# A new layout for the staged queries and keys: rows interleaved by copy, whole-row writes, eight key reads a row

## The chip, the cores and the metric

The kernel runs on one core of a Trainium2 chip, in one launch. The metric is device time in microseconds (us). TensorE (PE) multiplies, VectorE (DVE) and ScalarE (ACT) work element by element, GpSimd (POOL) does element work from SBUF, and SyncE (SP) computes nothing here: it issues DMAs, one after the other, in the order in which they are written. 16 DMA engines carry them out.

## The reference

One transformer layer over 64 sequences of 128 tokens and width 256: gated cross-attention with 16 heads of 16 columns (causal), then a gated feed-forward net of width 1024.

```python
x = x + tanh(g_xattn[0]) * xattn(layernorm(x), ctx, ctx, Wq, Wk, Wv, Wo, bo)
x = x + tanh(g_ffn[0]) * ffn(layernorm(x), w1_w, w1_s, w2_w, w2_s, h1_w, h1_s, h2_w, h2_s, w3_w, w3_s)

# xattn: qh, kh, vh = q @ Wq, k @ Wk, v @ Wv for each of 16 heads
scores = einsum('bhsd,bhtd->bhst', qh, kh) / sqrt(16), causal
out    = einsum('bhst,bhtd->bhsd', softmax(scores), vh); out @ Wo.T + bo
# ffn
h = silu(x @ w1.T * w1_s) * (x @ w2.T * w2_s)
h = gelu(h @ h1.T * h1_s); h = gelu(h @ h2.T * h2_s); h @ w3.T * w3_s
```

## The kernel before

A block is two sequences (`ROWS = 2`, called rows here), so there are 32 blocks. The program is a prologue (`PROLOGUE`, block 0's attention, while the feed-forward weights are loaded in 11 chunks of 1 MB and rounded by ACT and tested by DVE), then a loop whose body (`ORDER`) does the feed-forward of block n-1 and the attention of block n, and begins block n+1. The two strings are lists of steps; every engine walks the same list and takes the steps that are its own. A `+` on a step means that it is for the next block. So the order on each queue is fixed by hand, and engines meet by semaphores only.

Queries and keys are kept to high precision by splitting each number into a high part (ACT writes it) and a low part (DVE writes it), in `q_parts` and `k_parts`. A score needs all four products of a query part with a key part. To get them in one matmul, the 16 head columns are laid out four times over the partitions: 16 columns x 2 query parts x 2 key parts are 64 partitions, half an array, and the two halves (`e` = 0, 1) hold two heads. `q4` holds this layout for the queries (the stationary operand). `k4` holds the keys, with a slot for each half `e`; the other half of a slot is zero, set once at the start (line 446). The head columns must change partition, so they travel through HBM:

* steps `kw`, `qw` (`write_parts`, line 331) write the parts to `k_saved`, `q_saved`: one DMA of 512 KB each a block;
* steps `kr.r`, `qr.r` (`place_parts`, line 342) read them back for row r: four DMAs of 128 KB each for keys and for queries, for each of the two rows. All are issued by SP.

PE's step `S.t` (`scores`, line 932) makes the scores of four heads, t = 0 to 3 of row 0 and 4 to 7 of row 1. `S.0` waits for all DMAs of row 0 (`q_placed[0]`, `k_placed[0]`), `S.4` for those of row 1. In the loop's order SP issues near the end of the body, for the next block, `kr.0`, `qr.0`, `qr.1`, then the residual load `lr` (`xres`, which waits for DVE's `x1`), and after the jump back `kr.1`, the loads `lc` (`cT`) and `lx` (`x_in`), and then the first transpose `D.0` of the probabilities (`pT`, line 367). PE issues `S.0` for the next block near the end of the body, and `S.4` early in the following one.

The time "to landing" of a DMA is from the start of its issue on SP to the last of its semaphore's sixteen increments.

Of the kernel before, what the change touches and what calls it, by code (L numbers as in the profile page):

```python
# [11 lines left out]
F32 = mybir.dt.float32  # L12
F32R = mybir.dt.float32r
# [5 lines left out]
P = 128  # L19
ROWS = 2  # L20
# [39 lines left out]
def program(nc, x, xT_in, cT_in, gains, attn_w, bo, w_all, scale_cols, w3s, out):  # L60
# [5 lines left out]
    KE = E // P  # L66
    KF = F // P
    NQ = ROWS * H // 4
    QROW = H // 4
# [16 lines left out]
    HALF = P // 2  # L86
# [3 lines left out]
    with ExitStack() as ctx:  # L90
        def sb(name, shape, dt=F32):
            return ctx.enter_context(nc.sbuf_tensor(name, shape, dt))
# [4 lines left out]
        def sem(name):  # L97
            return ctx.enter_context(nc.semaphore(name))
# [32 lines left out]
        COPIES = 4  # L131
        q_parts = sb("q_parts", [P, 2, ROWS, KE, P], F32R)
        k_parts = sb("k_parts", [P, 2, ROWS, KE, P], F32R)
        q4 = sb("q4", [P, ROWS, QROW, KE, P], F32R)
        k4 = sb("k4", [P, ROWS, 2, QROW, KE, P], F32R)
        q_saved = nc.dram_tensor("q_saved", [2, ROWS, P, KE * P], F32, kind="Internal").ap()
        k_saved = nc.dram_tensor("k_saved", [2, ROWS, P, KE * P], F32, kind="Internal").ap()
        vs = sb("vs", [P, ROWS, H, VCOLS], BF16)
        v_rest = sb("v_rest", [P, ROWS, E])
        PSLOTS = 4  # L140
# [68 lines left out]
        q_placed = [sem("q_placed0"), sem("q_placed1")]  # L209
        k_placed = [sem("k_placed0"), sem("k_placed1")]  # L210
# [35 lines left out]
        def wait(eng, s, value):  # L246

            if not isinstance(value, int) or value > 0:
                eng.wait_ge(s, value)
# [55 lines left out]
        def _(sp):  # L305
            def hold(s, value):
                if not isinstance(value, int) or value > 0:
                    sp.wait_ge(s, value)
                    sp.sem_inc(sp_waited)
# [21 lines left out]
            def write_parts(n, kind):  # L331

                parts, saved = (q_parts, q_saved) if kind == "qw" else (k_parts, k_saved)
                hold(*((q_hi_ready, KE * n + KE) if kind == "qw" else (k_hi_ready, n + 1)))
                hold(*((q_lo_ready, KE * n + KE) if kind == "qw" else (k_lo_ready, n + 1)))
                for placed in q_placed if kind == "qw" else k_placed:
                    hold(placed, 16 * COPIES * n)
                sp.dma_start(saved.rearrange("a r p x -> p (a r) x"),
                             parts[:].rearrange("p a r m t -> p (a r) (m t)").bitcast(F32))\
                    .then_inc(q_written if kind == "qw" else k_written, 16)  # L340

            def place_parts(n, kind, row):

                if kind == "kr" and isinstance(n, int) and n == 0 and row == 0:
                    sp.wait_ge(keys_cleared, 1)
                hold(q_written if kind == "qr" else k_written, 16 * n + 16)
                for ready in scores_ready:
                    hold(ready, NQ // 2 * n + QROW // 2 * (row - 1))
                for e in range(2):
                    for copy in range(2):  # L350
                        at = e * HALF + copy * HALF // 2
                        if kind == "qr":
                            src = q_saved[:, row, e * HALF:(e + 1) * HALF].rearrange("a (d j) x -> d a (j x)", j=QROW)
                            sp.dma_start(q4[at:at + HALF // 2, row].rearrange("p j m t -> p (j m t)").bitcast(F32), src)\
                                .then_inc(q_placed[row], 16)
                        else:
                            src = k_saved[copy, row, e * HALF:(e + 1) * HALF].rearrange("(d j) x -> d (j x)", j=QROW)
                            sp.dma_start(k4[at:at + HALF // 2, row, e].rearrange("p j m t -> p (j m t)").bitcast(F32),
                                         src.unsqueeze(1).broadcast_to([HALF // QROW, 2, QROW * KE * P]))\
                                .then_inc(k_placed[row], 16)  # L360

            def transpose_probs(n, t):

# [17 lines left out]
            def body(n, ffn_on=True, attn=True, next_head=True, weights=False):  # L381
                for kind, k, ahead in table(n):
                    blk = n + ahead
                    here = next_head if ahead else attn
                    if kind == "lx" and here and not (isinstance(blk, int) and blk == 0):
                        load_x(blk)
                    if kind == "lt" and here and not (isinstance(blk, int) and blk == 0):
                        load_xT(blk)
                    if kind == "lr" and here:
                        load_residual(blk)  # L390
                    if kind == "lc" and here and not (isinstance(blk, int) and blk == 0):
                        load_c(blk)
                    if kind in ("qw", "kw") and here:
                        write_parts(blk, kind)
                    if kind in ("qr", "kr") and here:
                        place_parts(blk, kind, k)
                    if kind == "D" and here:
                        transpose_probs(blk, k)
                    if kind == "mv" and ffn_on:
                        move_x1(n - 1)  # L400
                    if kind == "sy" and not (isinstance(n, int) and n < 2):
                        store(n - 2)
# [8 lines left out]
            with sp.If(sp.value_load(flag[0:1, 0:1]) > 0):  # L411
                sp.wait_ge(chunk_rounded, CHUNKS)
                sp.wait_ge(chunk_tested, CHUNKS)
                for i in range(CHUNKS, 2 * CHUNKS):
                    slot, use = i % STAGES, i // STAGES
                    at = i % CHUNKS * CHUNK
# [484 lines left out]
        def _(pe):  # L901
# [30 lines left out]
            def scores(n, t):  # L932

                row, j = t // QROW, t % QROW
                wait(pe, masked_ready, n * NQ + t - 1)
                if j == 0:
                    wait(pe, q_placed[row], 16 * COPIES * (n + 1))
                    wait(pe, k_placed[row], 16 * COPIES * (n + 1))
                for m in range(KE):
                    last = pe.matmul(s_bank[t % SBANKS][:, m * TOK:(m + 1) * TOK].rearrange("p (e t) -> p e t", e=2),  # L940
                                     q4[:, row, j, m], k4[:, row, :, j, m], start=True, stop=True)
                last.then_inc(scores_ready[t % SBANKS], 1)

            def probs_values(n, t):
# [15 lines left out]
            def run(general, first):  # L960
# [17 lines left out]
                def body(n, ffn_on=True, attn=True, next_head=True, weights=False):  # L978
# [8 lines left out]
                    for kind, k, ahead in table(n):  # L987
# [38 lines left out]
                        if kind == "S" and here:  # L1026
                            scores(blk, k)
# [89 lines left out]
```

## Time and profile before

| | before |
|---|---|
| median of 3 runs | 1812.17 us (1812.05 to 1812.89) |
| the profiled execution's own time | 1812.89 us |
| its span, first to last instruction | 1811.1 us |
| busy: PE, PE weight load, DVE, ACT, POOL | 1725.6, 1477.4, 1411.4, 1318.3, 1078.0 us |
| mean granted clock of TensorE | 0.981 |
| DMA queue of SP | 219.23 MB, its packets fill 47.2% of 16 engines' span |
| one loop pass, from one `kr.1` to the next | about 54 us |

Busy times overlap, since the engines work side by side. The span is cut by the page into 40 slices of 45 us: PE is busy for nine tenths or more of all but the first and the last, and the granted clock of TensorE is below full only in the first two and a little beyond the end of the work. The DMA engines are busy nine and seven tenths of the first two slices, and four to five tenths of the rest. A DMA instruction in the rows of SP has as its duration the time in which SP is issuing it, not the time in which the data moves.

### The profile page before, as it was taken

Reading aid. Unit: us, or ns where it says so; the run is one execution under the profiler, and the core shown is the slowest. Engines: PE = TensorE matmul, PEld = TensorE weight load, DVE = VectorE, ACT = ScalarE, POOL = GpSimd, SP = SyncE. Lnnn points to the kernel's source line nnn. Section 1 sums busy time; section 2 is a strip of 40 time slices with the busy share of each in tenths; the row PEclk is TensorE's granted clock in tenths of the full one; section 3 lists DMA queues with packets and bytes.
Section 4 is the critical chain, followed back from the end, with each engine's and each line's share of the span. In section 5 each row is a group of like instructions: output and inputs, shape, how many; then the busy total and the mean of one; then the engine's idle time right before and its main releaser. Section 6 shows DMA issues by size and latency. Waiting matters only on the chain.

```text
span 1811.1 us, 39669 instructions
## 1 busy us (share of the span) xinstructions
PE 1725.6 (95%) x11014; PEld 1477.4 (82%) x11014; DVE 1411.4 (78%) x3059; ACT 1318.3 (73%) x3014; POOL 1078.0 (60%) x1389
## 2 busy tenths in 40 slices
PE   3399999999999999999999999999999999999998
PEld 2288888888888888888888888888888888888876
DVE  4778887777888778888778888777888777788774
ACT  3477777778777777777778777778777777877774
POOL 2566656566656566565566665556665656665652
PEclk7599999999999999999999999999999999999999
DMA  9744555544455444454544454544454544445420
GB/s 286 219 118 116 135 127 145 132 114 116 121 138 132 133 121 115 117 145 122 137 121 117 112 145 122 143 121 118 110 139 125 145 125 117 115 126 129 126 59 7
DMA packets 370971, 231.38 MB, mean 128 GB/s; under 512 B 283136, under 2 KB 340736, under 8 KB 369408
## 3 DMA queue, kind: packets, MB, share of 16 engines
q1 hardware_dynamic: 368784, 219.23, 47.2%
q10 hardware_dynamic: 2160, 11.81, 1.9%
q8 instruction: 13, 0.21, 0.0%
q14 instruction: 14, 0.11, 0.0%
HBM read 113.53 MB, written 41.94 MB: 86 GB/s over the span
## 4 chain that ended last, share of the span: by engine, by line
PE 84%; DVE 7%; issue 4%; DMA 2%; POOL 1%; ACT 1%; DVEq 0%; SPq 0%; POOLq 0%; ACTq 0%
PE ffn L965 65%; PE work L905 12%; PE pv L956 3%; PE s_bank L940 3%; DVE negmax L613 2%; DMA pT<-p_parts 1%; PE work L1045 1%; DVE probs L605 1%; DVE y L715 1%; DVE x2T_lo L743 1%; DVE exp_bias L615 1%; DVE ha L653 1%; DVE x2n L738 0%; POOL p_parts L465 0%; DMA aw<-in_attn_w 0%
## 5 line engine op out<-in xcount | busy, mean ns | idle before, releaser
L965 PE MATMUL ffn<-hb,W 128*128 128x512 f32 x2048 | 510.4, 399 | 1.2 <-POOL hb L502 1.2
L965 PE MATMUL ffn<-ha,W 128*128 128x512 f32 x2048 | 477.8, 393 | 0.9 <-POOL ha L497 0.9
L965 PEld LDWEIGHTS ffn<-ha,W 128*128 128x128 f32 x2048 | 382.0, 188 | 83.8 <-POOL ha L497 2.1
L647 DVE TENSOR_REDUCE full<-ffn 128x256 f32<-128x512 f32 x512 | 344.5, 686 | 121.6 <-PE ffn L965 89.2
L965 PEld LDWEIGHTS ffn<-hb,W 128*128 128x128 f32 x2048 | 375.6, 188 | 76.9 <-POOL hb L502 2.1
L810 ACT ACTIVATE probs<-probs,exp_bias 128x128 f32<-128x128 f32 x1024 | 324.3, 391 | 84.1 <-DVE exp_bias L615 82.6
L465 POOL TENSOR_TENSOR p_parts<-probs,p_parts 128x512 f16<-128x512 f32 x256 | 301.1, 1176 | 20.5
L463 POOL CAST p_parts<-probs 128x512 f16<-128x512 f32 x256 | 159.5, 623 | 184.9 <-ACT probs L810 169.8
L965 PE MATMUL ffn<-x2T_hi,W 128*128 128x256 f32 x1024 | 253.6, 287 | 11.5 <-DVE x2T_lo L743 7.4
L828 ACT ACTIVATE full<-full,cols 128x256 f32<-128x256 f32 x512 | 253.5, 495 | 0.0
L605 DVE SCALAR_TENSOR_TENSOR probs<-s_bank,rstd,causal 128x512 f32<-128x512 f32 x256 | 190.6, 745 | 79.7 <-PE s_bank L940 79.1
L965 PE MATMUL ffn<-x2T_lo,W 128*128 128x256 f32 x1024 | 247.4, 280 | 0.0
L502 POOL TENSOR_TENSOR hb<-full,hb 128x256 fp32r<-128x256 f32 x256 | 188.7, 737 | 77.8 <-ACT full L828 68.4
L965 PEld LDWEIGHTS ffn<-x2T_hi,W 128*128 128x128 f32 x1024 | 193.1, 189 | 22.6 <-DVE x2T_lo L743 13.0
L827 ACT ACTIVATE ha<-full,cols 128x256 fp32r<-128x256 f32 x256 | 129.3, 505 | 107.0 <-DVE full L647 106.6
L497 POOL TENSOR_TENSOR ha<-full,ha 128x256 fp32r<-128x256 f32 x256 | 184.3, 737 | 24.0 <-ACT ha L842 19.7
L965 PEld LDWEIGHTS ffn<-x2T_lo,W 128*128 128x128 f32 x1024 | 193.3, 189 | 0.0
L613 DVE TENSOR_REDUCE negmax<-probs 128x4 f32<-128x512 f32 x256 | 173.6, 678 | 2.2
L965 PE MATMUL ffn<-W,ha 128*128 128x256 f32 x1024 | 146.5, 288 | 6.1 <-DVE full L647 6.1
L827 ACT ACTIVATE hb<-full,cols 128x256 fp32r<-128x256 f32 x256 | 128.1, 500 | 25.1 <-DVE full L647 24.3
L965 PEld LDWEIGHTS ffn<-W,ha 128*128 128x128 f32 x1024 | 128.2, 189 | 18.8 <-issue 16.7
L851 ACT ACTIVATE full<-ffn,half_s 128x256 f32<-128x256 f32 x256 | 119.5, 467 | 27.8 <-POOL ha L497 20.9
(81 smaller groups left out, 2416.9 us busy)
## 6 DMA issues: line engine op xcount, KB each, us to landing
k<-k_saved SPq DMA_DIRECT2D x256, 128.0 KB, 2.7
q<-q_saved SPq DMA_DIRECT2D x256, 128.0 KB, 2.7
k_saved<-k_parts SPq DMA_DIRECT2D x32, 512.0 KB, 3.0
q_saved<-q_parts SPq DMA_DIRECT2D x32, 512.0 KB, 3.0
wnat<-in_ffn_w ACTq DMA_DIRECT2D x11, 1024.0 KB, 7.3
xT<-in_x_T SPq DMA_DIRECT2D x32, 256.0 KB, 2.9
cT<-in_ctx_T SPq DMA_DIRECT2D x32, 256.0 KB, 2.8
x_in<-in_x SPq DMA_DIRECT2D x32, 256.0 KB, 2.9
```

Source lines behind the costliest of these rows:

```text
L463: pool.tensor_copy(p_parts[:, t % 2, 0], probs[:, t % PSLOTS]).then_inc(p_hi_ready, 1)
L465: pool.tensor_tensor(p_parts[:, t % 2, 1], probs[:, t % PSLOTS], p_parts[:, t % 2, 0], ALU.subtract)\
L497: pool.tensor_tensor(ha_lo[:, k], full[:, k % 4], ha_hi[:, k], ALU.subtract)\
L502: pool.tensor_tensor(hb_lo[:, k], full[:, k % 4], hb_hi[:, k], ALU.subtract)\
L605: dve.scalar_tensor_tensor(probs[:, slot], s_bank[t % SBANKS][:].rearrange("p (h t) -> p h t", h=4), rstd[:, t // QROW:t // QROW + 1], cau ...
L613: dve.tensor_reduce(negmax[:, slot], probs[:, slot], AX_X, ALU.max, negate=True).then_inc(max_ready, 1)
L647: dve.tensor_reduce(full[:, m % 4], src[:].rearrange("p (a t) -> p t a", a=2), AX_X, ALU.add).then_inc(done, 1)
L810: last = act.activation(probs[:, slot, h], probs[:, slot, h], ACT.Exp, bias=exp_bias[:, slot, h:h + 1])
L827: act.activation(hi[:, m], f, ACT.Gelu, scale=scales[:, m:m + 1]).then_inc(hi_sem, 1)
L828: act.activation(f, f, ACT.Gelu, scale=scales[:, m:m + 1]).then_inc(hi_sem, 1)
L905: last = pe.matmul(dst, lhsT(kt), rhs(kt), start=kt == 0, stop=kt == KE - 1)
L965: return pe.matmul(dst, w, h, **flags)
```

## The change

The scratch tensors get the partition as their outermost dimension, so that a partition's whole 4 KB (2 parts x 2 rows x 1 KB) is one run, and a write is 128 runs of 4 KB where it was 512 runs of 1 KB. In `q4` and `k4` the four copies of a head column are put on neighbouring partitions, where each copy had a range of its own: copy c of column i of a half is on partition 4i + c. A read therefore takes every fourth partition and moves runs of 1 KB where they were 4 KB. Queries keep four DMAs a row, each over 32 partitions from end to end of the array. A key DMA had copied one source part twice by a stride of zero; now each copy and each half is a DMA of its own, 16 partitions and 64 KB, eight a row. `k4` swaps the dimensions `e` and `j`, which changes the distance between the two slots that a matmul reads and not their number. The bytes that are moved stay the same.

```diff
-        k4 = sb("k4", [P, ROWS, 2, QROW, KE, P], F32R)
-        q_saved = nc.dram_tensor("q_saved", [2, ROWS, P, KE * P], F32, kind="Internal").ap()
-        k_saved = nc.dram_tensor("k_saved", [2, ROWS, P, KE * P], F32, kind="Internal").ap()
+        k4 = sb("k4", [P, ROWS, QROW, 2, KE, P], F32R)
+        q_saved = nc.dram_tensor("q_saved", [P, 2, ROWS, KE * P], F32, kind="Internal").ap()
+        k_saved = nc.dram_tensor("k_saved", [P, 2, ROWS, KE * P], F32, kind="Internal").ap()
...
-                sp.dma_start(saved.rearrange("a r p x -> p (a r) x"),
-                             parts[:].rearrange("p a r m t -> p (a r) (m t)").bitcast(F32))\
+                sp.dma_start(saved.rearrange("p a r x -> p (a r x)"),
+                             parts[:].rearrange("p a r m t -> p (a r m t)").bitcast(F32))\
...
-                for e in range(2):
-                    for copy in range(2):
-                        at = e * HALF + copy * HALF // 2
-                        if kind == "qr":
-                            src = q_saved[:, row, e * HALF:(e + 1) * HALF].rearrange("a (d j) x -> d a (j x)", j=QROW)
-                            sp.dma_start(q4[at:at + HALF // 2, row].rearrange("p j m t -> p (j m t)").bitcast(F32), src)\
-                                .then_inc(q_placed[row], 16)
-                        else:
-                            src = k_saved[copy, row, e * HALF:(e + 1) * HALF].rearrange("(d j) x -> d (j x)", j=QROW)
-                            sp.dma_start(k4[at:at + HALF // 2, row, e].rearrange("p j m t -> p (j m t)").bitcast(F32),
-                                         src.unsqueeze(1).broadcast_to([HALF // QROW, 2, QROW * KE * P]))\
-                                .then_inc(k_placed[row], 16)
+                for copy in range(COPIES):
+                    if kind == "qr":
+                        sp.dma_start(q4[copy:P:COPIES, row].rearrange("p j m t -> p j (m t)").bitcast(F32),
+                                     q_saved[:, copy % 2, row].rearrange("(p j) x -> p j x", j=QROW))\
+                            .then_inc(q_placed[row], 16)
+                    else:
+                        for e in range(2):
+                            sp.dma_start(k4[e * HALF + copy:(e + 1) * HALF:COPIES, row, :, e]
+                                         .rearrange("p j m t -> p j (m t)").bitcast(F32),
+                                         k_saved[e * HALF:(e + 1) * HALF, copy // 2, row]
+                                         .rearrange("(p j) x -> p j x", j=QROW)).then_inc(k_placed[row], 16)
...
-                    wait(pe, k_placed[row], 16 * COPIES * (n + 1))
+                    wait(pe, k_placed[row], 16 * COPIES * 2 * (n + 1))
...
-                                     q4[:, row, j, m], k4[:, row, :, j, m], start=True, stop=True)
+                                     q4[:, row, j, m], k4[:, row, j, :, m], start=True, stop=True)
```

SP's queue at the end of the loop body and from the jump to its end, before (`k` and `q` are `k4` and `q4`; the shape is that of the DMA as the instruction carries it):

```order
L358 DMA k<-k_saved 32x1x1024 [waits scores_ready0,scores_ready1]
L358 DMA k<-k_saved 32x1x1024 x3
L354 DMA q<-q_saved 32x1x1024 [waits q_written,scores_ready0,scores_ready1]
L354 DMA q<-q_saved 32x1x1024 x3
L354 DMA q<-q_saved 32x1x1024 [waits q_written,scores_ready0,scores_ready1]
L354 DMA q<-q_saved 32x1x1024 x3
L324 DMA xres<-in_x 128x2x256 [waits x1_ready]
```

The same place of the same queue now:

```order
L356 DMA k<-k_saved 16x4x256 [waits scores_ready0,scores_ready1]
L356 DMA k<-k_saved 16x4x256 x7
L351 DMA q<-q_saved 32x4x256 [waits q_written,scores_ready0,scores_ready1]
L351 DMA q<-q_saved 32x4x256 x3
L351 DMA q<-q_saved 32x4x256 [waits q_written,scores_ready0,scores_ready1]
L351 DMA q<-q_saved 32x4x256 x3
L324 DMA xres<-in_x 128x2x256 [waits x1_ready]
```

Four more DMAs of keys stand ahead of the eight of queries, and each is of another shape.

SP's queue at the top of the loop body before, with the names of the loads after the keys:

```order
L358 DMA k<-k_saved 32x1x1024 [waits scores_ready0,scores_ready1]
L358 DMA k<-k_saved 32x1x1024 x3
L308 REGISTER_ALU
L329 ISA [waits v_ready]
L329 DMA cT<-in_ctx_T 128x512
```

And now:

```order
L356 DMA k<-k_saved 16x4x256 [waits scores_ready0,scores_ready1]
L356 DMA k<-k_saved 16x4x256 x7
L308 REGISTER_ALU
L329 ISA [waits v_ready]
L329 DMA cT<-in_ctx_T 128x512
```

Here too four DMAs more stand ahead of `cT`, `x_in` and the first transpose. No other step moved, on this or on another engine.

## Rows read from the trace of the kernel before

**Rows 1.** The page: its span, and the shares of the chain by engine.

```profile
span 1811.1 us, 39669 instructions
...
PE 84%; DVE 7%; issue 4%; DMA 2%; POOL 1%; ACT 1%; DVEq 0%; SPq 0%; POOLq 0%; ACTq 0%
```

**Rows 2.** PE's waits from 400 to 1600 us: total, times, longest, all us.

```profile
PE ffn L965 <- DVE x2T_lo L743: 6.1, 22, 0.4
PE ffn L965 <- DVE full L647: 4.1, 23, 0.2
PE ffn L965 <- DVE y L715: 2.5, 12, 0.3
PE s_bank L940 <- DVE probs L605: 0.6, 3, 0.2
```

**Rows 3.** The chain that ended last, in the prologue: start, us.

```profile
15.92 3.28 DMA k_saved<-k_parts
...
23.92 6.54 DMA q<-q_saved
...
40.76 10.44 DMA pT<-p_parts
```

**Rows 4.** SP's timeline in one loop pass: start, duration us, DMAs issued.

```profile
939.74 2.50 SPq L358 DMA_DIRECT2D k<-k_saved  x4
942.50 5.16 SPq L354 DMA_DIRECT2D q<-q_saved  x8
949.00 0.41 SPq L324 DMA_DIRECT2D xres<-in_x  x1
950.12 2.46 SPq L358 DMA_DIRECT2D k<-k_saved  x4
...
957.51 1.29 SPq L367 DMA_TRANSPOSE pT<-p_parts  x1
```

**Rows 5.** PE's weight loads for S.0 and S.4 in that pass.

```profile
949.32 0.30 PEld L940 LDWEIGHTS s_bank<-k,q 128*128 128x128 f32 x2
...
957.58 0.30 PEld L940 LDWEIGHTS s_bank<-k,q 128*128 128x128 f32 x2
```

**Rows 6.** DMA issues from 939 to 953 us: size, median us to landing.

```profile
k<-k_saved SPq DMA_DIRECT2D x8, 128.0 KB, 2.8
q<-q_saved SPq DMA_DIRECT2D x8, 128.0 KB, 2.7
```

**Rows 7.** Groups by line from 400 to 1600 us: count, busy us, mean ns, idle before.

```profile
L965 PE MATMUL ffn<-x2T_lo,W 128*128 128x256 f32 x704 | 169.4, 279 | 0.0
...
L940 PE MATMUL s_bank<-k,q 128*128 128x256 f32 x354 | 73.8, 300 | 0.6 <-DVE probs L605 0.6
```

**Rows 8.** Issue durations by tile over the whole span, ns min/median/max.

```profile
L358 SPq DMA_DIRECT2D k<-k_saved x256: 544/592/955, 19.3 to 1707.3; - x128
L338 SPq DMA_DIRECT2D k_saved<-k_parts x32: 375/391/392, 15.9 to 1674.1; - x32
L329 SPq DMA_DIRECT2D cT<-in_ctx_T x32: 352/352/511, 1.7 to 1654.5; - x32
```

**Rows 9.** DMA from 936 to 937 us: packets of 1 KB only.

```profile
DMA packets 339, 0.35 MB, mean 346 GB/s; under 512 B 1, under 2 KB 339, under 8 KB 339
...
q1 hardware_dynamic: 339, 0.35, 101.3%
```

**Rows 10.** DMA from 943 to 948 us: placing packets of 4 KB.

```profile
DMA packets 363, 0.99 MB, mean 198 GB/s; under 512 B 122, under 2 KB 122, under 8 KB 363
...
q1 hardware_dynamic: 363, 0.99, 71.7%
```

**Rows 11.** Busy by stretch in the prologue; last columns: PE clock, DMA share, GB/s.

```profile
26.00:30.00 4.00, 0.00 (x0) 0.00 (x0) 0.00 (x0) 0.00 (x0) 0.00 (x0) 0.50 1.05 231
```

**Rows 12.** SP's timeline at the start of the program.

```profile
1.22 0.42 SPq L405 DMA_DIRECT2D aw<-in_attn_w  x1
1.69 0.44 SPq L329 DMA_DIRECT2D cT<-in_ctx_T  x1
```

More of the change, by code:

```diff
@@ L336, in write_parts @@
                 for placed in q_placed if kind == "qw" else k_placed:
-                    hold(placed, 16 * COPIES * n)
-                sp.dma_start(saved.rearrange("a r p x -> p (a r) x"),
-                             parts[:].rearrange("p a r m t -> p (a r) (m t)").bitcast(F32))\
+                    hold(placed, 16 * COPIES * (1 if kind == "qw" else 2) * n)
+                sp.dma_start(saved.rearrange("p a r x -> p (a r x)"),
+                             parts[:].rearrange("p a r m t -> p (a r m t)").bitcast(F32))\
                     .then_inc(q_written if kind == "qw" else k_written, 16)
```

## The prediction

> **What bounds the kernel now.** I read the page first. Of the chain that ended last, 84% is PE and 2% DMA [rows 1]: the reader should see a kernel that pays for what delays PE and for little else. Next, PE's waits from 400 to 1600 us, some 22 loop passes: together they are 13.3 us, 0.6 us a pass, and none of them ends with a DMA [rows 2]. So in the loop the placing of queries and keys is hidden, and the questions are by how much, and whether the change uses that up. The one stretch where it isn't hidden is the prologue: the chain passes through the write of the keys (3.28 us), the landing of the last query read (6.54 us), and later a transpose that takes 10.44 us to land [rows 3].
>
> The slack in the loop comes from SP's timeline beside PE's. SP issues the four key reads of row 0 from 939.74, the eight query reads (both rows) from 942.50, the residual at 949.00, the four key reads of row 1 from 950.12 [rows 4]. The distance from one read to the next, the pitch, is 2.50 us plus a gap of 0.04 over four, 0.635 us; a new step costs SP another 0.22. The last query read of row 0 thus starts at 942.50 + 3 x 0.635 = 944.4 and lands 2.7 us later [rows 6], at 947.1; S.0 loads its weights at 949.32 [rows 5]. Slack 2.2 us. The last key read of row 1 starts at 950.12 + 3 x 0.635 = 952.0 and lands at 954.8 with its 2.8 us [rows 6]; S.4 comes at 957.58 [rows 5]. Slack 2.8 us. SP stands still for 1.3 us ahead of the residual, and has but two short loads between the end of the key reads (952.58) and the transpose at 957.51 [rows 4].
>
> **The change part by part.** *The matmuls.* Their number and shape stay; `k4` is read as two runs of 128 columns 1 KB apart, where it was 4 KB. A score matmul takes 300 ns in the mean, one of 256 columns in a single run 279 [rows 7]. That bounds the price of a distance: 21 ns x 512 = 11 us, to be won or lost. I take 0: the score matmuls come in pairs between other work, so that the first of a pair explains the difference as well, and both distances are jumps between the same two runs.
>
> *The write.* 128 runs of 4 KB for 512 of 1 KB. SP issues it in 0.39 us [rows 8]. In a stretch with 1 KB packets alone, 339 packets fill 101.3% of 16 engines for 1 us [rows 9]: 16 x 1.013 / 339 = 48 ns each, so a write takes 32 x 48 ns = 1.5 us of each engine, and if the bytes set the pace, 8 packets of 4 KB take the same 1.5. At the 237 ns that a 4 KB packet takes below it would be 1.9. It is on the path once, in the prologue: 0 us, within 0.4 either way.
>
> *Packets of the reads.* From 943 to 948 us the placing packets of 4 KB move 198 GB/s at a share of 71.7% [rows 10], 276 GB/s when busy: 4096 B x 16 / 276 GB/s = 237 ns a packet. Four packets of 1 KB at 48 ns are 192. So the DMA time of a read need not grow by the cut into 1 KB, and may fall. In the prologue, from 26 to 30 us, the engines are full (1.05) at only 231 GB/s [rows 11]: 4096 x 16 / 220 = 298 ns a packet, against 192. Block 0's 512 read packets of 4 KB would free up to 512 x (298 - 192) / 16 = 3.4 us, half of it ahead of S.0, whose query landing is on the chain [rows 3], the rest ahead of the transposes. Should only a single packet's overhead count, the gain is 0; if 1 KB packets fared as badly as the old ones in that stretch, 298 / 4 = 75 ns, it is 0 too. The bounds are 0 and -3.4 us; I take -1.5, near the middle, since the key reads and the query reads change in different ways. The Trainium skill, on the page "SBUF — State Buffer", section "Door 1: The DMA port swizzle", says that DMA bandwidth depends on how many of the 16 ports the partitions reach, and that partitions 32 apart share one. By it the old 32 neighbouring partitions reach 8 ports; every fourth of 128 reaches all 16, every fourth of 64, as in a key read, still 8. The rows agree in direction: 237 and 298 ns against 4 x 48 in the write, which covers all partitions.
>
> *Issue on SP, the term that decides.* A key row needs 8 issues where it was 4, a query row 4 as before: 8 more a block. How long SP issues one of the new shape stands in no row. The nearest are the old reads, 0.59 us and a pitch of 0.635 [rows 4, 8]; the write, 0.39, and `cT`, 0.35 [rows 8]; and two transfers issued back to back at the start of the program, each with source and destination of one shape, 1.69 - 1.22 = 0.47 us apart [rows 12]. The number of runs doesn't decide: the write has 512 and is issued in two thirds of the time of a read with 32. What sets the old reads apart is that their source is 16 x 2 runs and their destination 32. The new ones have the same shape on both sides, like the write. So I take 0.47 and keep 0.635 as the other end.
>
> With 0.47: keys of row 0 from 939.74 to 943.5, queries from 943.7, the last of row 0 at 945.1, landed at 947.8, ahead of S.0 by 1.5 us. `qr.1` ends at 947.7, still ahead of the residual, which does not move. Keys of row 1: last issue at 950.12 + 7 x 0.47 = 953.4, landed at 956.2, ahead of S.4 by 1.4 us. The two loads are out 2 us before the transpose. The loop pays 0.
>
> Sum, against the profiled execution's own time of 1812.89 us (its span of 1811.1 [rows 1] and 1.8 around it): loop 0, matmuls 0, write 0, prologue -1.5, so 1811.4. That execution lies 0.72 us above the median of the runs, which gives **1810.7 us**.
>
> **Rivals.** *SP's queue becomes the bound (slower).* If the new reads keep the old pitch of 0.635, the last query read of row 0 starts at 939.74 + 11 x 0.635 + 0.22 = 946.9 and lands at 949.6: S.0 late by 0.3. `qr.1` ends at 950.3, so the residual is pushed to 950.4 and, with the same 1.12 us from it to the next key read, `kr.1` begins at 951.5, its last read starts at 956.0 and lands at 958.7 (the 2.7 of the quicker kind): S.4 late by 1.1 us in all, 0.3 of it already paid. 30 passes of 1.1 us are 33 us: **1844 us**. It decides from the pitch at which the slack is gone: for S.0 (949.32 - 939.74 - 0.22 - 2.7) / 11 = 0.60, for S.4, with 16 + 7 pitches in a row, (957.58 - 939.74 - 0.44 - 0.1 - 1.12 - 2.7) / 23 = 0.59. For it: all 512 old reads have that pitch. Against it: the write, of 1 KB runs and equal shapes, at 0.39. The Trainium skill's page "DMA: Bandwidth & Descriptors", section "Rules for kernel authors", speaks on this side: transfers under 64 KB are mostly overhead, and small ones should be joined, where the change cuts key reads from 128 to 64 KB. By that rule eight reads cost nearly what eight of the old ones did, which is this rival. The trace has no read of 64 KB.
>
> *The issue grows with the runs (slower still).* At 0.8 us, say, SP needs another 23 x 0.165 = 3.8 us a pass: 1844 + 114 = 1958 us. The write speaks against it.
>
> *The prologue gives more (faster).* If the freed DMA time also shortens the transpose that lands after 10.44 us, where key and query reads in the loop take 2.8, the prologue could give 5 us: 1807 us. For it: engines filled to 1.05; against: weight chunks fill them too, and their bytes stay.
>
> **How the numbers follow.** The forecast (loop untouched, prologue 0 to -3.4) has 0.62; SP's queue the bound 0.25; the issue longer still 0.03; the prologue or the matmuls giving more 0.10. About 0.2%, 3.6 us, is what a measurement of this kernel can tell from no change. So faster 0.10, the same 0.62, slower 0.28. The likeliest case by itself is 1808.5 to 1813.5. The range must take in the second case, else 28 in 100 stay out: 1807 to 1850.
>
> **What would show it.** In the changed profile: issue durations of the key and query reads, 0.43 us or so at a pitch under 0.5, or 0.59; PE's waits in the loop, with no row on a DMA of `k` or `q`, or one of 0.3 at S.0 and 0.8 at S.4 each pass; a query read that lands in 2.7 us or less; the mean of the score matmuls, 300 ns; the first landing of queries in the prologue (30.46 in the sum of the chain's row, 23.92 + 6.54) one to two us earlier. A pitch between 0.5 and 0.59 would leave the number standing with its term mis-sized. A PE wait on `k` or `q` in most passes would make the prediction wrong, and so would a different score matmul.

## The result, and the profile after

The changed kernel takes 1858.83 us (median of 4 runs, 1850.79 to 1863.51), the kernel before 1812.11 us beside it: a ratio of 1.0252, 95% interval 1.0217 to 1.0288. The forecast was 1810.7 us, in a range of 1807 to 1850. It was wrong: where 1.4 us were to be won, 46.7 are lost, and the time lies 8.8 us beyond the end of the range. The profiled execution took 1868.9 us, its span 1867.1, so it is 10 us slower than the median; the spread of the runs matters below.

The page of the changed kernel, parts 4 and 6:

```profile
PE 56%; SPq 29%; issue 6%; DMA 6%; DVE 1%; POOL 1%; ACT 0%; POOLq 0%; DVEq 0%
PE ffn L964 45%; SPq L356 15%; SPq L351 8%; PE work L904 6%; SPq L366 4%; DMA k<-k_saved 4%; DMA pT<-p_parts 2%; PE s_bank L939 2%; PE pv L955 2%; SPq L324 1%; SPq L309 0%; PE work L1044 0%; DMA aw<-in_attn_w 0%; DVE full L639 0%; DVE full L632 0%
...
k<-k_saved SPq DMA_DIRECT2D x512, 64.0 KB, 2.3
q<-q_saved SPq DMA_DIRECT2D x256, 128.0 KB, 2.7
```

PE's share of the chain fell from 84% [rows 1] to 56%. SP's queue, which had 0%, has 29%: the issuing of keys (L356) and queries (L351) is now work on which the end hangs, in a kernel where SP computes nothing.

PE's waits from 400 to 1600 us, where [rows 2] had none on a DMA (total, times, longest, us):

```profile
PE s_bank L939 <- DMA k<-k_saved: 27.0, 21, 1.9
PE s_bank L939 <- DMA q<-q_saved: 4.8, 19, 0.7
PE ffn L964 <- DVE full L646: 3.9, 22, 0.2
```

Once a pass PE waits for a key read, and nearly as often for a query read. The waits on `x2T_lo` and `y` are gone, for a PE that comes late finds them done.

SP's timeline of a late pass, to be laid beside [rows 4]:

```profile
980.05 5.02 SPq L356 DMA_DIRECT2D k<-k_saved  x8
985.42 5.19 SPq L351 DMA_DIRECT2D q<-q_saved  x8
990.78 0.46 SPq L324 DMA_DIRECT2D xres<-in_x  x1
992.09 5.03 SPq L356 DMA_DIRECT2D k<-k_saved  x8
997.47 0.34 SPq L329 DMA_DIRECT2D cT<-in_ctx_T  x1
998.15 0.40 SPq L314 DMA_DIRECT2D x_in<-in_x  x1
998.96 1.29 SPq L366 DMA_TRANSPOSE pT<-p_parts  x1
```

Eight key reads take 5.02 us of issue where four took 2.50: the pitch is (5.02 + 0.04) / 8 = 0.63 us, as before. PE's weight loads for S.0 of blocks 0 and 1, then S.0 and S.4 of the pass above, and S.0 of block 31 (in brackets the idle time before, and what ended it):

```profile
29.56 0.72 PEld L939 LDWEIGHTS s_bank<-k,q 128*128 128x128 f32 x3 [11.33 <-DMA q<-q_saved]
107.61 0.50 PEld L939 LDWEIGHTS s_bank<-k,q 128*128 128x128 f32 x2 [2.52 <-issue]
990.12 0.30 PEld L939 LDWEIGHTS s_bank<-k,q 128*128 128x128 f32 x2 [0.40 <-issue]
998.75 0.30 PEld L939 LDWEIGHTS s_bank<-k,q 128*128 128x128 f32 x2 [1.44 <-DMA k<-k_saved]
1760.85 0.30 PEld L939 LDWEIGHTS s_bank<-k,q 128*128 128x128 f32 x2 [0.31 <-issue]
```

The last key read of row 1 starts at 992.09 + 7 x 0.635 = 996.5 and needs 2.3 us: it lands at 998.8, and S.4 loads at 998.75. The same for the kernel before, at blocks 1 and 31:

```profile
87.31 0.50 PEld L940 LDWEIGHTS s_bank<-k,q 128*128 128x128 f32 x2 [0.64 <-issue]
...
1704.94 0.31 PEld L940 LDWEIGHTS s_bank<-k,q 128*128 128x128 f32 x2
```

These two marks cut the profiled loss in two. Up to S.0 of block 1 it is 107.61 - 87.31 = 20.3 us; in the 30 passes from there to block 31 it is (1760.85 - 107.61) - (1704.94 - 87.31) = 35.6 us, 1.19 a pass (from pass 10 to pass 30 it is 1.06; the first passes lose more). The rest of the program takes as long as before. So the loss has two parts, and only the loop's had been a rival.

In the prologue it is the transposes of the probabilities. The chain, to be read beside the 10.44 us of [rows 3], and a stretch of it by windows, columns as in [rows 11]:

```profile
40.34 23.70 DMA pT<-p_parts
...
73.49 13.22 DMA pT<-p_parts
...
42.00:48.00 6.00, 3.33 (x11) 2.44 (x9) 3.78 (x4) 1.56 (x2) 0.00 (x0) 0.78 1.58 171
```

A transpose's landing took 23.70 us, with the DMA engines full and moving 171 GB/s. ACT's queue loads the feed-forward weights in 1 MB chunks at the same time.

### The profile page after: what moved, and what is told of

Same layout as the page of the kernel before. It is cut to its first block, busy times and chain, and to the rows that moved or that the text cites. A ratio compares the mean times of both kernels' runs of the same rounds, so it can differ in the third digit from the quotient of the medians.

```text
span 1867.1 us, 39954 instructions
## 1 busy us (share of the span) xinstructions
PE 1730.6 (93%) x11014; PEld 1482.3 (79%) x11014; DVE 1389.0 (74%) x3059; ACT 1319.2 (71%) x3014; POOL 1075.4 (58%) x1389
## 4 chain that ended last, share of the span: by engine, by line
PE 56%; SPq 29%; issue 6%; DMA 6%; DVE 1%; POOL 1%; ACT 0%; POOLq 0%; DVEq 0%
PE ffn L964 45%; SPq L356 15%; SPq L351 8%; PE work L904 6%; SPq L366 4%; DMA k<-k_saved 4%; DMA pT<-p_parts 2%; PE s_bank L939 2%; PE pv L955 2%; SPq L324 1%; SPq L309 0%; PE work L1044 0%; DMA aw<-in_attn_w 0%; DVE full L639 0%; DVE full L632 0%
## 5 line engine op out<-in xcount | busy, mean ns | idle before, releaser
L964 PE MATMUL ffn<-x2T_lo,W 128*128 128x256 f32 x1024 | 251.4, 283 | 0.0
L939 PE MATMUL s_bank<-k,q 128*128 128x256 f32 x512 | 113.9, 315 | 64.5 <-DMA k<-k_saved 39.7
```

What stands on the lines that cost most here:

```text
L964: return pe.matmul(dst, w, h, **flags)
```

## The experiments

**The loop: eight issues or the layout.** The first two kernels part the number of issues from the layout. The first keeps the new layout and leaves out every second key read, so half of the key copies are stale:

```diff
...
-                        for e in range(2):
+                        for e in [copy % 2]:
                             sp.dma_start(k4[e * HALF + copy:(e + 1) * HALF:COPIES, row, :, e]
...
```

> The changed kernel with four key reads a row instead of eight: each copy of the keys is placed for one half only, so half of the key copies are left out; shape, runs and layout of every read that stays are those of the changed kernel. SP theory (the number of issues at a pitch of 0.635 us on SP is what makes the loop longer): the loop pass returns from 55.03 to 53.97 us, PE's waits on k and q in the loop vanish, and the total comes to between 1811 and 1825 us, the upper part being what the prologue may keep. Runs theory (reads of 1 KB runs land too late or crowd the DMA engines): half the key bytes go, yet the query reads keep their runs, the pass stays above 54.5 us and the total above 1830 us. Prologue theory (20 us of the profiled execution's 56 are lost before the second S.0, by transposes that run beside weight chunks): if that depends on SP's issue times, it shrinks here too.

The second keeps the old layout with its 4 KB runs and cuts each key read in two:

```diff
-                            sp.dma_start(k4[at:at + HALF // 2, row, e]...,
-                                         src.unsqueeze(1).broadcast_to([HALF // QROW, 2, QROW * KE * P]))
+                            for b in range(2):
+                                sp.dma_start(k4[at + b:at + HALF // 2:2, row, e]..., src)
...
```

> The kernel before, its layout, scratch tensors and runs of 4 KB kept, with each key read cut into two of 16 partitions and 64 KB: eight issues a key row. SP theory: it lengthens like the changed kernel, the pass to about 55.0 us, and the total to 1844 to 1865 us, with PE waiting on k at S.4. Runs theory: the runs stay 4 KB, so the total stays within 0.3% of 1812 us. Shape theory (an issue costs 0.59 us because source and destination differ in shape): here both sides are 16 x 1024, the issue falls to about 0.4 us, and the total stays at 1812.

Measured: 1822.44 us for the first (10 runs, 1811.95 to 1830.45; ratio 1.0039, 1.0013 to 1.0065), 1855.35 for the second (1.0209, 1.0145 to 1.0273). Of the second, PE's waits from 400 to 1600 us and the issue of keys, ns min/median/max:

```profile
PE s_bank L941 <- DMA k<-k_saved: 26.5, 22, 1.3
...
L359 SPq DMA_DIRECT2D k<-k_saved x512: 491/589/1219, 18.8 to 1756.1; - x171
```

The first has no wait on keys or queries in the loop and a pass of 53.95 us (before 53.97); the second has the changed kernel's wait on keys (hardly the one on queries, 0.2 us in all) and a pass of 54.71. So the layout without more issues costs the loop nothing. Eight more issues a block do cost it: 0.74 us a pass with the old layout, 1.06 with the new. Between these two, the issues of the old layout are some 5 to 10 ns shorter (586 and 589 ns against 596 and 594), 0.2 us over the 24 of a block; what is left of the 0.3 is not separated. The second kernel also has 16 runs on each side, equal shapes, onto every second partition, and still 589 ns: equal shapes alone don't make an issue cheap. Both lose in the prologue too, S.0 of block 1 coming at 105.32 and 106.95 us (before 87.31); the profiled execution of the first is its slowest, 8 us above its median.

**What sets the pitch.** A kernel without the layer (its output is a copy of `x`), called the probe here, issues six DMAs of one shape in a row on SP, in twelve shapes. Two of them (`to(n, step, i, size)` is `n` partitions of an SBUF tensor, every `step`-th):

```diff
+series(lambda i: sp.dma_start(to(32, 1, i, 1024), w_all[0:32, 0:1024]))
+series(lambda i: sp.dma_start(to(32, 4, i, 1024), w_all[0:32, 0:1024]))
```

> No layer at all: x is copied to the output, then SP issues series of six DMAs back to back, each series in a shape of its own. It measures the pitch of issues by shape. If a differing shape on the two sides sets the 0.635 us, only the old key read (16 x 2 onto 32) shows it and all others about 0.47. If fewer than 128 partitions set it, those of 64, 32 and 16 show it, with 1 KB and 4 KB runs alike. If reading anything back to back sets it, all show it.

SP's issues of it, ns min/median/max. The first issue of a series is shorter as a rule, so the median is what to read; the pitch is 43 ns more.

```profile
L59 SPq DMA_DIRECT2D wide<-in_ffn_w x6: 375/432/652, 28.2 to 30.8; - x6
L62 SPq DMA_DIRECT2D wide<-in_ffn_w x6: 531/596/599, 38.4 to 41.5; - x6
L65 SPq DMA_DIRECT2D wide<-in_ffn_w x6: 346/421/422, 48.1 to 50.3; - x6
L68 SPq DMA_DIRECT2D wide<-in_ffn_w x6: 311/420/423, 53.7 to 55.9; - x6
L71 SPq DMA_DIRECT2D wide<-in_ffn_w x6: 499/594/596, 58.7 to 61.8; - x6
...
L80 SPq DMA_DIRECT2D wide<-in_x x6: 399/508/1343, 73.4 to 76.5; - x6
L83 SPq DMA_DIRECT2D wide<-in_x x6: 343/432/433, 86.3 to 88.6; - x6
L86 SPq DMA_DIRECT2D wide<-in_x x6: 604/605/665, 91.8 to 95.1; - x6
L89 SPq DMA_DIRECT2D wide<-in_x x6: 589/595/598, 97.6 to 100.8; - x6
L92 SPq DMA_DIRECT2D wide<-in_ffn_w x6: 578/592/594, 103.2 to 106.4; - x6
```

L65 and L71 are both 32 partitions with one run of 4 KB each; only the destination differs, neighbouring partitions in one and every fourth in the other: 421 against 594 ns. L83 and L86 are the same pair with four runs of 1 KB: 432 against 605. L68 (16 partitions, 64 KB) costs what L65 (128 KB) does, and L89 has the shape of the new key read, L92 that of the old one. So an issue costs some 0.42 us, and 0.17 more for a destination that steps over partitions, or for a source of 16 x 2 runs onto 32. The old reads paid the surcharge for one reason, the new ones for the other. L62, 64 neighbouring partitions, pays it as well; that I can't explain. None of the three theories fits alone: the step of the destination, which makes the difference in both pairs, was in none of them. The number of runs isn't free either: on 128 partitions four runs of 1 KB cost 508 ns (L80) and one of 4 KB 432 (L59).

To see whether the pitch alone decides the loop, the kernel before got 32 issues a block for its 16 (keys and queries both in reads of 16 neighbouring partitions, source and destination of one shape):

```diff
-                    for copy in range(2):
-                        at = e * HALF + copy * HALF // 2
+                    for copy in range(COPIES):
+                        at = e * HALF + copy * (HALF // COPIES)
+                        to = slice(at, at + HALF // COPIES)
...
```

> The kernel before, its scratch tensors and 4 KB runs kept, but each copy of a half gets 16 neighbouring partitions and a DMA of its own, for queries and keys: 32 issues a block for the queries and keys of two rows, where the kernel before has 16 and the changed one 24, each of 16 x 1024 on both sides with neighbouring partitions. In the probe such a shape was issued every 0.465 us, one with every fourth partition, or with a source of 16 x 2, every 0.635. Pitch theory: issues of 0.42 us here, S.0 just in time, S.4 late by about 0.5 us, a pass of 54.3 to 54.8 us in spite of the most issues of all. Count theory (0.635 us whatever the shape): 31 pitches in a row end 8 x 0.635 = 5 us later than in the changed kernel, the pass is about 60 us and the total near 2000 us.

```profile
L359 SPq DMA_DIRECT2D k<-k_saved x512: 302/420/902, 19.4 to 1746.9; - x171
...
PE s_bank L940 <- DMA k<-k_saved: 19.8, 22, 1.0
```

A single run took 1849.28 us. Of its 37 us over the kernel before, 27 lie in the prologue (S.0 of block 1 at 114.45). In the loop the issue falls to 420 ns, and 16 issues more a block than before cost 0.20 us a pass (54.17), where 8 more at 0.635 cost 1.06. So the count of issues doesn't decide; their summed time fits better. PE's wait on keys is still 0.9 us a pass, and the pass grows by less, since the waits that [rows 2] show behind it have gone or shrunk (that on `x2T_lo`, 0.3 a pass, and that on `y`, 0.1). Another 0.3 is busy time of PE, 53.1 us a pass for 53.4 before, and why that is less no run shows. A new wait is not to be read as a loss of its size.

**The loop: moving the keys.** If SP is late only because too much stands in a row, moving the keys should give the loop back. I tried two places. The first, ahead of the late transposes, with `kr.1` at the end of the body:

```diff
-    S.1 g.0 kr.1 s.2 ...    p.4 PV.4 ...    D.7 nm.1 p.6 kr.0+ e.6 ...    O.1 qr.1+ ...
+    S.1 g.0 s.2 ...    p.4 kr.0+ PV.4 ...    D.7 nm.1 p.6 e.6 ...    O.1 kr.1+ qr.1+ ...
```

> The changed kernel with all its reads, in another order on SP: the key reads of row 0 stand ahead of the sixth transpose of the probabilities instead of behind the eighth, and those of row 1 at the end of the loop body ahead of the second query row, instead of after the jump. SP theory: the same number of issues at the same pitch fits into SP's idle time, S.0 and S.4 find their data, the pass returns to about 54.0 us, and the total to 1811 to 1828 us. Runs theory: no change, above 1840 us. If the transposes that now stand behind the key reads come too late, PE waits for pT and the pass exceeds 54.3 us.

The expected time was missed by far, and its last clause came true: 1952.42 us (1.0764, 1.0718 to 1.081), and a pass of 57.98. The eight key issues stand now ahead of D.6, and the transposes behind them are what PE waits for, once or twice a pass:

```profile
PE pv L955 <- DMA pT<-p_parts: 49.8, 40, 1.7
```

The second place is a gap of 7.1 us of SP's queue right after D.3, where nothing is late behind it:

```diff
-    ... S.6 mv D.3 Q.1+ PV.2 ...    D.7 nm.1 p.6 kr.0+ e.6 ...
+    ... S.6 mv D.3 kr.0+ Q.1+ PV.2 ...    D.7 nm.1 p.6 e.6 ...
```

> The changed kernel with one step moved in the loop: the key reads of row 0 for the next block are issued right after the fourth transpose, where SP stood idle for 7.1 us in the changed kernel (961.34 to 968.50), instead of behind the eighth. SP theory: 5 us of issues fit into that idle time, so no transpose is late, S.0 and S.4 find their data with 0.5 us or more to spare, the pass returns from 55.04 to 54.0 us, and the total comes to 1812 to 1830 us, the width being the prologue's. If the eight reads delay the fifth transpose after all, the pass stays above 54.5 us, as it did at 57.98 where they stood ahead of the seventh transpose.

1828.51 us (10 runs, 1820.16 to 1837.67; 1.0076, 1.0054 to 1.0099), a pass of 54.00, and in PE's waits from 400 to 1600 us no row on keys or queries is left:

```profile
PE ffn L964 <- DVE x2T_lo L742: 5.8, 21, 0.4
PE ffn L964 <- DVE full L646: 3.9, 22, 0.2
PE ffn L964 <- DVE y L714: 3.2, 15, 0.3
PE s_bank L939 <- DVE probs L604: 0.2, 1, 0.2
```

This one step in the order gives back 30.3 us of the 46.7, with the new layout and all its issues. The profile, of its slowest execution, shows where the rest is: S.0 of block 1 at 109.76.

**The prologue: what the transposes collide with.** The theory was that packets of 256 B on SP's queue share the engines with packets of 8 KB on ACT's, and wait behind them. First the chunks' runs were cut to 2 KB, in the kernel above and in the one before:

```diff
-    act.dma_start(wnat[:, i % STAGES], w_all[:, at:at + CHUNK])
+    act.dma_start(wnat[:, i % STAGES], w_all[:, at:at + CHUNK].rearrange("p (a c) -> p a c", a=4))
...
```

> The kernel of the run before it, and the weight chunks of the prologue loaded in runs of 2 KB where they were 8 KB (a gap of 16 bytes between the runs in SBUF keeps them apart); the bytes and the number of DMAs stay. Collision theory (the prologue's loss of up to 20 us comes from transposes of 256 B packets that share the DMA engines with packets of 8 KB): the transposes at 37 to 41 us land in under 12 us where they took 18 and 24, the second S.0 comes at about 87 us or sooner in place of 107, and the total at 1800 to 1812 us. If what matters is only that the two kinds of transfer are in flight together, whatever the run, the second S.0 stays at 100 us or later and the total at 1820 or more.

> The kernel before with weight chunks in runs of 2 KB and nothing else. Collision theory: its transposes in the prologue take 10 and 11 us to land beside the chunks; they come down to 5 to 8, and the total falls by 3 to 8 us, to 1804 to 1809. Otherwise 1812, or more if more packets cost the DMA engines time.

1818.69 us (1.003, 1.0012 to 1.0048) and 1811.98 (0.9994, 0.9976 to 1.0013): 9.8 us off the first, nothing off the second. The two first transposes land in 13.52 and 11.11 us, where the kernel with 8 KB runs had 19.94 and 26.32. In the kernel before they land in 7.88 and 8.56 us for 10.33 and 11.18, and the time doesn't move. So the direction holds for the landings, but both totals lie above what the collision theory expected, 1800 to 1812 and 1804 to 1809. Then SP itself issued the last seven chunks between the transposes, so that all are on one queue:

```diff
+    if kind == "C" and weights:
+        sp.wait_ge(chunk_rounded, k - STAGES + 1)
+        sp.wait_ge(chunk_tested, k - STAGES + 1)
+        sp.dma_start(wnat[:, k % STAGES], w_all[:, k * CHUNK:(k + 1) * CHUNK]).then_inc(chunk_in[k % STAGES], 16)
...
```

In the kernel before, twice, and in the kernel with the moved keys:

> The kernel before with the last seven weight chunks of the prologue issued by SP, between its transposes of the probabilities, where ACT issued them beside the transposes. Bytes, runs of 8 KB and consumers stay; what changes is that chunk and transpose stand one behind the other in one queue instead of being taken in turns from two. Collision theory (a transpose's packets of 256 B each wait for one of 8 KB from the other queue): transposes in the prologue land in 3 to 6 us where they took 10 and 11, the second S.0 comes at 78 to 84 us where it came at 87.3, the total at 1803 to 1809, and the outliers at 1826 and 1829 among the runs of the kernel before are gone. If the order of the queues does not matter, 1812 or, where SP's waits for a chunk hold up a transpose, 1812 to 1825.

> The kernel before with the chunks on SP's queue once more, in five rounds, as its gain of 0.17% had an interval that nearly reached 1. Collision theory: 1810.5 us against 1812.3, ratio 0.998 to 0.9995, and no run above 1814.

> The changed kernel with its key reads of row 0 after the fourth transpose (the loop pass was 54.0 us so), and the same last seven weight chunks on SP's queue. Collision theory: the prologue's loss goes as well; total 1805 to 1815 us where the kernel with ACT's chunks had 1820 to 1838, with a spread under 5 us. If the loss has another cause in the new reads (four more issues a key row, 5 us of SP's time ahead of the transposes), it stays at 1815 to 1830.

Landings of the transposes that were issued from 30 to 80 us, min/median/max, in the changed kernel:

```profile
L366 SPq DMA_TRANSPOSE pT<-p_parts x6: 1232/2116/6160, 37.5 to 73.5; - x6
...
DMA to landing us min/median/max: 3.3/15.5/23.7
```

With the moved keys and the chunks on SP:

```profile
L366 SPq DMA_TRANSPOSE pT<-p_parts x8: 1231/1314/4237, 37.0 to 75.5; - x8
...
DMA to landing us min/median/max: 3.1/5.1/8.7
```

And in the kernel before with the chunks on SP:

```profile
L367 SPq DMA_TRANSPOSE pT<-p_parts x8: 1231/1247/3063, 35.8 to 72.5; - x8
...
DMA to landing us min/median/max: 3.2/4.7/6.0
```

The moved keys then take 1817.57 us (1.0031, 1.002 to 1.0043), 10.9 less than with the chunks on ACT. That is above the 1805 to 1815 of the collision theory, and in the range of the other one, by which the four more issues a key row have a price of their own. The kernel before gains little, 1810.53 (0.9983, 0.9968 to 0.9998) and again 1811.47 (0.9991, 0.9982 to 1.0): some 0.1%, at the edge of what can be measured, less than the 3 us at least that were expected, and the best version of this study. Its outliers are gone: none of 21 runs is above 1813.01, where the kernel before, run beside it, had up to 1826.57. Its first transposes in this arrangement land in 3.38 and 4.32 us (before 10.33 and 11.18), yet its loop begins only 5 us sooner in the profile, and loses 2.4 again by S.0 of block 31.

These two kernels differ by the change and the moved keys alone. S.0 of block 1 in the profile of the kernel before with the chunks on SP, then of the one with the moved keys:

```profile
82.26 0.55 PEld L945 LDWEIGHTS s_bank<-k,q 128*128 128x128 f32 x2
...
87.66 0.50 PEld L944 LDWEIGHTS s_bank<-k,q 128*128 128x128 f32 x2 [2.37 <-issue]
```

From there to S.0 of block 31 both take 1620.0 us. So what is left of the loss in these profiles, 5.4 of 5.7 us of span, lies in the prologue.

Last, the chunks on SP in the changed kernel with its loop as it is, and in the kernel before the residual's load of the prologue moved behind the row-1 reads, which shifts those by 0.63 us:

> The changed kernel, its loop as it is, with the last seven weight chunks of the prologue on SP's queue. With the loop mended and the chunks on ACT's queue the median was 1828.5, with both mended 1817.6, so the chunks were worth 10.9 us. If the two losses add, this kernel comes to 1858.8 - 10.9 = 1848 us, 1845 to 1851, with a spread under 6 us, and its loop pass stays at 55.0 us. If the prologue's shift also changed the loop, it is outside that.

```diff
-    e.2 lr kr.1 S.1 qr.1 S.2 ...
+    e.2 kr.1 S.1 qr.1 lr S.2 ...
```

> The kernel before with one DMA moved in the prologue: SP issues the residual load of block 0 behind the reads of row 1 instead of ahead of them, so that these are issued 0.63 us sooner. Layout, reads, loop and the queues of the weight chunks stay. Timing theory (the prologue's loss is a matter of when transposes, chunks and loads meet, and the kernel before has happened on a good meeting): the runs spread up to 1825 or 1830 us, with a median above 1814. Layout theory (the loss needs the new reads): 1810 to 1814 us, as before.

1851.69 us (1.0214, 1.0196 to 1.0233) for the first, just above the expected 1845 to 1851, 7.1 below the changed kernel (four runs each, whose ranges overlap) and with its loop waits intact (27.4 us on keys in the same stretch). In its profile S.0 of block 1 comes at 92.23, 15.4 us sooner, the 30 passes from there to block 31 take 1653.2 us as in the changed kernel, and the span is 15.5 shorter, twice what the medians give. The profiled execution of the changed kernel was its slowest, 10 us above the median; since the loop is so steady, these 10 us were probably lost in the prologue, which only a second trace could show. The second has 1811.6 us (0.999, 0.9972 to 1.0008): a shift of that size alone doesn't bring the collision on. Its first two transposes even land sooner, in 7.03 and 6.63 us, with no gain in time.

## Why the prediction was wrong

**The step that failed** is the pitch of the new reads: "What sets the old reads apart is that their source is 16 x 2 runs and their destination 32. The new ones have the same shape on both sides, like the write. So I take 0.47". Half of it was true, as L92 against L65 shows: the old source is what makes the old reads dear. But the equal shape was taken for the only condition, and none of the cheap rows (the write, `cT`, the two at the start) had a destination that steps over partitions, which every new read has. Measured: 594 ns of issue and a pitch of 0.635.

**The rival carried the numbers.** With 0.635 it gave S.4 late by 1.1 us a pass and 33 us in all; the loop lost 1.06 a pass in its later passes and 35.6 us in the trace. Its total of 1844 is still 15 us short of the measured 1858.8, and the upper end of the range stood on it alone, with nothing for a prologue that gets worse. Its thresholds, a pitch of 0.60 for S.0 and 0.59 for S.4, were not tested, for no kernel had a pitch near them. The Trainium skill's page "DMA: Bandwidth & Descriptors", section "Rules for kernel authors", had spoken for this rival, by joining small transfers, and the runs agree: two reads of 64 KB cost SP twice what one of 128 KB did, 2 x 0.635 us.

**The prologue, -1.5 us, has the wrong sign.** It cost 20.3 us in the trace. Its first part, quicker packets, isn't shown either. S.0 of block 0 came at 29.56 for 30.50, although the last query read ahead of it was issued 2.5 us later, behind four more key reads. But the old reads reach 29.31 and 29.27 in the two profiles with the chunks on SP, where nothing differs up to there, and the new ones 30.49 with the moved keys; so 0.94 us is within what one execution differs from the next. With the old packets of 4 KB and eight key reads a row, the query read that was issued as late landed in 3.4 us, where the new one took 3.1 and the old one, issued earlier, 6.5. So most of the shorter landing comes with the later issue. By the reckoning of the prediction a placing packet of 1 KB took 57 ns from 26 to 30 us (241 GB/s at a share of 0.84), where I had 48. Above all, the step counted only DMA time and not what stands behind on SP's queue: eight more issues ahead of D.0, four more ahead of block 1's S.0, 2.5 us, and it took the transposes as things that could only gain. S.4 of block 0 alone came 3.3 us later, at 43.22 for 39.91. The collision with the weight chunks was visible in [rows 3] as a landing of 10.44 us against 2.8 for a read in the loop, and was read as room to win. It was the third rival's evidence, and it pointed to a risk.

**What held.** *Matmuls, 0:* from 400 to 1600 us the median score matmul is 282 ns (before 281).

```profile
L939 PE MATMUL s_bank<-k,q x344: 274/282/472, 417.3 to 1599.9; 128*128 128x256 f32 x172
```

The mean of the group is 307 for 300, and the waits fall in it. *Write, 0:* its issue fell from 391 to 342 ns, and it lands in 2.7 us. *Issue grows with the runs:* hardly at the size of these reads, L83 against L65 being 432 to 421 ns, though L80 against L59 shows 76 ns more for 512 runs than for 128.

**The ledger of the timed medians.** Changed kernel 1858.8; keys in the gap 1828.5, so the loop's queue is 30.3 us; chunks on SP 1817.6, so the collision is 10.9 there, but 7.1 measured without the moved keys, so these terms add only roughly; 5.5 us over the kernel before remain, 7.0 over the kernel before with the same arrangement. Their profiles put 5.4 of it ahead of block 1's S.0 and nothing in the loop. S.4 of block 0 is late by 3.1 already (41.50 for 38.40), behind eight more issues; 2.5 would be the four more key issues ahead of block 1's S.0, by count and not by a run.

**What stays open.** Why the collision comes on. In the kernel before it is mild; it is strong with the new layout and the old number of issues (in the slowest execution of the half-keys kernel), and with the old layout and more issues (22.72 and 23.72 us for the second transpose), so neither the layout nor the number is needed for it, and it is not brought on by a shift of 0.63 us. Among 10 runs of the half-keys kernel one took 1811.95 us and one 1830.45, so it seems that the same program meets it in some executions and not in others. The runs show what makes it mild, not what sets it off.

## What to carry to other kernels

Count a queue's issues and price each by a row of the same access pattern in every respect: a shape that no row has is an unknown, and its dear end is then as likely as the cheap one. Where the queue's slack is smaller than what the dear end needs, look first for a gap further up in its order, since a move of one step can give back what the issues cost; and look at what the move pushes back, for the wrong gap costs more than the fault. A landing that is far above the usual in one stretch is a sign of a contention that can get worse, not only of time to be won.

## What the runs showed of the hardware

*Issue time by access pattern.* SP's issue of a DMA took 420 ns for 16 or 32 neighbouring partitions (64 or 128 KB) and 594 ns when the destination took every fourth one, but 596 ns for 64 neighbouring ones; four runs a partition for one added 11 ns at 32 partitions and 76 at 128.

*Placing rates.* Query packets of 1 KB onto every fourth partition moved somewhat faster than those of 4 KB onto 32 neighbouring ones. From 986 to 989 us of the changed kernel, a stretch that is query placing for the most part:

```profile
DMA packets 532, 0.48 MB, mean 160 GB/s; under 512 B 64, under 2 KB 532, under 8 KB 532
...
q1 hardware_dynamic: 532, 0.48, 49.1%
```

That is 160 / 0.491 = 326 GB/s while busy, against 276 [rows 10], and 50 ns for each of the 468 packets of 1 KB. Over the whole stretch of the query reads it is less, 320 (985.4 to 991.5 us) against 286 (942.5 to 950 us before). Whether the spread over the partitions makes the gain isn't shown. In the probe the series of L71 ran at 298 GB/s while busy and that of L65, neighbouring partitions, at 250; but L65's reads also followed each other faster, and L92, neighbouring partitions at L71's pitch, had 287. L89, the shape of the new key read, had 264. Nothing of a gain reaches the time, for the engines were not what the loop waited for.

*Two queues on the same engines.* With the keys in the gap, the transposes landed in up to 26.3 us with 8 KB runs on another queue beside them, 13.5 with 2 KB runs, and 8.7 with the 8 KB runs on their own queue. The Trainium skill's page "DMA: Bandwidth & Descriptors", section "Queues, rings and completion order", says that each engine takes turns between its queues a packet at a time. That agrees with the direction of all three, since a queue of short packets then gets one short turn for each long turn of the other; how many descriptors stand in a turn here no run shows.
